# The convolutions' inverse row norms computed on GpSimd with a maximum and a power

## The diff under test

The guard (a maximum with 1e-24), the square root on ScalarE and four steps on VectorE are taken out for the convolutions' norms. In their place GpSimd takes the maximum and raises it to the power -0.5, in the slot called "nrm", ahead of its mov_lo of that slot's loop. The layer norms keep their steps. ScalarE's squares of the next use of a set now wait for the inverse norm of the last one instead of for its guard.

```diff
@@ -116,8 +116,6 @@
         self.put("hT_hi", (f, g), self.later(s, 3), last)
         self.put("hT_lo", (f, g), self.later(s, 3), last)
         self.put("sq", (f, g), self.later(s, 4), last)
-        self.put("guard", (f, g), self.later(s, 5), last)
-        self.put("root", (f, g), self.later(s, 6), last)
         self.put("nrm", (f, g), self.later(s, 6), last)
         free = NT * (p - 1)
         self.put("sta_hi", (f, g), max(self.later(s, 6), free), NT * p - 1)
@@ -213,10 +211,11 @@
         bn6 = [sb(f"bn6_{i}", [P, NT, 6]) for i in range(2)]
         mean = [sb(f"mean{i}", [P, NT, 3]) for i in range(2)]
         nbias = [sb(f"nbias{i}", [P, NT]) for i in range(2)]
-        ssum = [sb(f"ssum{i}", [P, NT, 2]) for i in range(2)]
-        var, rec, half = ([sb(f"{name}{i}", [P, NT]) for i in range(4)] for name in ("var", "rec", "half"))
-        pair = [sb(f"pair{i}", [P, NT, 2]) for i in range(4)]
+        ssum = [sb(f"ssum{i}", [P, NT]) for i in range(2)]
+        var, rec, half = ([sb(f"{name}{i}", [P, NT]) for i in range(2)] for name in ("var", "rec", "half"))
+        pair = [sb(f"pair{i}", [P, NT, 2]) for i in range(2)]
         rstd = [sb(f"rstd{i}", [P, NT]) for i in range(2)]
+        guarded, power = sb("guarded", [P, NT]), sb("power", [P, NT])
         rnorm = [sb(f"rnorm{i}", [P, NT]) for i in range(4)]
 
         w = [cst[:, i * D:(i + 1) * D] for i in range(3)]
@@ -262,11 +261,13 @@
         mean_done = by_set("mean_done", 2)
         nbias_done = by_set("nbias_done", 2)
         sq_done = sem("sq_done")
-        var_done = by_set("var_done")
-        root_done = by_set("root_done")
-        rec_done = by_set("rec_done")
-        est_done = by_set("est_done")
-        half_done = by_set("half_done")
+        var_done = by_set("var_done", 2)
+        root_done = by_set("root_done", 2)
+        rec_done = by_set("rec_done", 2)
+        est_done = by_set("est_done", 2)
+        half_done = by_set("half_done", 2)
+        guard_done = sem("guard_done")
+        power_set = sem("power_set")
         r_done = by_set("r_done")
         rdeg_done = sem("rdeg_done")
 
@@ -521,8 +522,7 @@
                     .then_inc(nbias_done[i], 1)
 
             for i in range(2):
-                nc.vector.memset(mean[i][:, :, 2:3], LN_EPS)
-                nc.vector.memset(ssum[i][:, :, 1:2], NORM_EPS * NORM_EPS).then_inc(eps_set, 1)
+                nc.vector.memset(mean[i][:, :, 2:3], LN_EPS).then_inc(eps_set, 1)
             dve.wait_ge(eps_set, 2)
             for s in range(plan.first, plan.end):
                 if 0 <= s + HI_AHEAD < SLOTS and is_cos(s + HI_AHEAD):
@@ -593,15 +593,6 @@
                         nc.vector.tensor_tensor(tiles(ht_lo[i][:, cols]), stage[:, ts, :],
                                                 tiles(ht_hi[i][:, cols]).bitcast(F32), ALU.subtract)\
                             .then_inc(stage_read[h], 1)
-                for f, g in plan.due("guard", s):
-                    i, n = norm_of(f, g)
-                    dve.wait_ge(sq_done, 2 * plan.nth("sq", (f, g)) + 2)
-                    nc.vector.tensor_reduce(var[2 + i][:, :], ssum[i][:, :, :], AX, ALU.max)\
-                        .then_inc(var_done[2 + i], 1)
-                for f, g in plan.due("nrm", s):
-                    i, n = norm_of(f, g)
-                    inverse_root(2 + i, n, rnorm[plan.cos_index[f, g] % 4])
-
                 for h, step in enumerate(["E_bn", "E_bn2"]):
                     for g in plan.due(step, s):
                         statistics(0, plan.nth(step, g), h, x_sb[g % 2], [x_in[g % 2]] * 2, 16 * (g // 2 + 1))
@@ -712,7 +703,7 @@
                 for f, g in plan.due("sq", s):
                     i, n = norm_of(f, g)
                     if n > 0:
-                        act.wait_ge(var_done[2 + i], n)
+                        act.wait_ge(r_done[2 + i], n)
                     act.wait_ge(stage_read[1], made(f, g))
                     for h, ts, _ in HALVES:
                         done = 2 * plan.nth("sq", (f, g)) + h
@@ -720,11 +711,8 @@
                             act.wait_ge(sq_done, done)
                         for t in range(NT)[ts]:
                             a = nc.scalar.activation(squares[:, t % HT, :], val[i][:, t, :], ACT.Square,
-                                                     accum_out=ssum[i][:, t, 0:1])
+                                                     accum_out=ssum[i][:, t:t + 1])
                         a.then_inc(sq_done, 1)
-                for f, g in plan.due("root", s):
-                    i, n = norm_of(f, g)
-                    half_root(2 + i, n)
                 for f, g in plan.due("sta_hi", s):
                     p = plan.pos[f, g]
                     if p > 1:
@@ -761,7 +749,18 @@
                                             mov_hi[:, s % RING_HI, cols].bitcast(F32), ALU.subtract)\
                         .then_inc(lo_pool, 1)
 
+            nc.gpsimd.memset(power[:, :], -0.5).then_inc(power_set, 1)
+            pool.wait_ge(power_set, 1)
             for s in range(plan.first, plan.end):
+                for f, g in plan.due("nrm", s):
+
+                    i, n = norm_of(f, g)
+                    pool.wait_ge(sq_done, 2 * plan.nth("sq", (f, g)) + 2)
+                    nc.gpsimd.tensor_scalar(guarded[:, :], ssum[i][:, :], NORM_EPS * NORM_EPS, None, ALU.max)\
+                        .then_inc(guard_done, 1)
+                    pool.wait_ge(guard_done, plan.cos_index[f, g] + 1)
+                    nc.gpsimd.tensor_tensor(rnorm[plan.cos_index[f, g] % 4][:, :], guarded[:, :], power[:, :],
+                                            ALU.pow).then_inc(r_done[2 + i], 1)
                 if 0 <= s + LO_AHEAD < SLOTS and not lo_on_dve(s + LO_AHEAD):
                     low_part(s + LO_AHEAD)
                 for f, g in plan.due("sta_lo", s):
```

## The program it belongs to

```python
def _adapt_conv(h, edge_weight, W, b, is_last):
    h = h @ W + b
    norm = jnp.linalg.norm(h, axis=-1, keepdims=True)
    nh = h / jnp.maximum(norm, EPS)                  # EPS = 1e-12
    cos = jnp.einsum('bij,bkj->bik', nh, nh)
    ew = edge_weight * cos
    h = jnp.einsum('bpq,bqc->bpc', ew, h)
    if not is_last:
        h = jax.nn.relu(h)
    return h

h = jnp.maximum(_layernorm(x), 0.0)
x = x + _L0_gnn_ref(h, adj, adj, W, b)               # relu([h, adj^T h / degree] W^T + b)
h = jnp.maximum(_layernorm(x), 0.0)
x = x + _L1_gnn_ref(h, adj, W0, b0, W1, b1, W2, b2)  # three _adapt_conv
```

## The kernel as it stood

| | before |
|---|---|
| median of 3 runs | 812.14 us |
| profiled execution: time, span | 811.21 us, 809.4 us |
| busy: TensorE, VectorE, ScalarE, GpSimd | 752.9, 564.1, 509.6, 578.3 us |
| chain that ended last: TensorE, VectorE, ScalarE, GpSimd | 68%, 13%, 10%, 3% |
| mov_lo on GpSimd, L760 | 384 times, 1310 ns each |
| sta_lo on GpSimd, L772, of val | 48 times, 1458 ns each |
| squares on ScalarE, L722 | 192 times, 300 ns each and 190 ns to read the sum |
| granted TensorE clock, mean | 0.986 |

### Its profile

How to read it: one execution, slowest core, us unless ns; L and a number is a source line. 1 busy time by engine, 2 the same in 40 slices (tenths; PEclk the granted TensorE clock), 3 DMA queues, 4 the chain that set the end, 5 groups by cost and what they waited for, 6 DMA issues and landing times.

```text
span 809.4 us, 11770 instructions
## 1 busy us (share of the span) xinstructions
PE 752.9 (93%) x3712; PEld 618.0 (76%) x3712; DVE 564.1 (70%) x1284; ACT 509.6 (63%) x1273; POOL 578.3 (71%) x452
## 2 busy tenths in 40 slices
PE   4958779999899999999999999999989999999997
PEld 3746668887678788888687788888777878888885
DVE  5746556778878666586968775676887966666663
ACT  6743546576785666577767554667678556565562
POOL 1206378893846888897474979988383888889986
PEclk9978999999999999999999999999999999999999
DMA  9980300004453360001643542000454320000001
GB/s 342 326 325 1 130 1 1 1 2 155 161 178 104 104 235 1 1 0 57 210 150 107 181 139 95 1 1 1 159 206 131 108 101 27 0 1 2 1 1 52
DMA packets 34254, 76.91 MB, mean 95 GB/s; under 512 B 1296, under 2 KB 17680, under 8 KB 34192
## 3 DMA queue, kind: packets, MB, share of 16 engines
q1 hardware_dynamic: 34192, 76.16, 27.2%
HBM read 71.96 MB, written 4.19 MB: 94 GB/s over the span
## 4 chain that ended last, share of the span: by engine, by line
PE 68%; DVE 13%; ACT 10%; issue 5%; POOL 3%; DMA 1%; POOLq 0%; ACTq 0%; DVEq 0%
PE gram L370 24%; PE ysum L392 21%; PE ysum L401 11%; PE stage L417 8%; PE stage L419 4%; DVE ew L475 3%; POOL mov_lo L760 2%; ACT mov_hi L638 2%; ACT squares L722 2%; ACT val L656 2%; DVE stage L553 2%; ACT h_sb L656 1%; DVE bn L492 1%; DVE mov_lo L484 1%; DVE pair L508 1%
## 5 line engine op out<-in xcount | busy, mean ns | idle before, releaser
L760 POOL TENSOR_TENSOR mov_lo<-ew,mov_hi 128x512 fp32r<-128x512 f32 x384 | 489.4, 1310 | 175.4 <-ACT mov_hi L638 155.4
L475 DVE SCALAR_TENSOR_TENSOR ew<-gram,rnorm,adjt_sb 128x512 f32<-128x512 f32 x384 | 268.2, 743 | 128.6 <-PE gram L370 110.4
L638 ACT ACTIVATE mov_hi<-ew 128x512 fp32r<-128x512 f32 x384 | 224.7, 629 | 177.2 <-DVE ew L475 117.0
L392 PE MATMUL ysum<-mov_hi,sta_hi 128*128 128x512 f32 x512 | 174.1, 411 | 11.8 <-POOL sta_lo L772 6.5
L392 PE MATMUL ysum<-mov_hi,sta_lo 128*128 128x512 f32 x512 | 164.4, 392 | 0.0
L401 PE MATMUL ysum<-mov_lo,sta_hi 128*128 128x512 f32 x512 | 159.0, 393 | 2.0 <-DVE mov_lo L484 1.3
L370 PE MATMUL gram<-ht_lo,ht_hi 128*128 128x512 f32 x384 | 126.7, 391 | 0.0
L370 PE MATMUL gram<-ht_hi,ht_lo 128*128 128x512 f32 x384 | 123.5, 393 | 1.8 <-DVE ew L475 1.7
L370 PE MATMUL gram<-ht_hi 128*128 128x512 f32 x384 | 122.8, 391 | 0.0
L392 PEld LDWEIGHTS ysum<-mov_hi,sta_hi 128*128 128x128 f32 x512 | 91.1, 190 | 36.7 <-issue 23.9
L401 PEld LDWEIGHTS ysum<-mov_lo,sta_hi 128*128 128x128 f32 x512 | 95.5, 188 | 28.4 <-POOL mov_lo L760 4.5
(11 more groups left out here) (43 smaller groups left out, 623.4 us busy)
## 6 DMA issues: line engine op xcount, KB each, us to landing
adj_sb<-in_adj SPq DMA_DIRECT2D x32, 1024.0 KB, 5.3
adjt_sb<-in_adj_t SPq DMA_DIRECT2D x32, 1024.0 KB, 4.9
x_sb<-in_x SPq DMA_DIRECT2D x8, 512.0 KB, 6.2
out<-x_sb SPq DMA_DIRECT2D x8, 512.0 KB, 3.2
cst<-in_consts SPq DMA_DIRECT2D x1, 640.0 KB, 5.1
```

Source lines behind the costliest of these rows:

```text
L392: mm = nc.tensor.matmul(ysum[:, part], sta[:, q * P:(q + 1) * P], mov_hi[:, s % RING_HI, part], start=(q == 0 and sta is hi), stop=False)
L475: nc.vector.scalar_tensor_tensor(out=ew[:, c % RING_EW, cols], in0=gram[:, c % 2, cols], scalar=rnorm[plan.cos_index[f, g] % 4][:, q:q + 1 ...
L638: nc.scalar.activation(mov_hi[:, s % RING_HI, cols], ew[:, c % RING_EW, cols], ACT.Copy)\
L760: nc.gpsimd.tensor_tensor(mov_lo[:, s % RING_LO, cols], ew[:, c % RING_EW, cols], mov_hi[:, s % RING_HI, cols].bitcast(F32), ALU.subtract)\
```

## Timing with the edit

Run time went up by 11.1%.

The changed kernel takes 905.58 us (median of 4 runs, 900.43 to 907.02) against 812.13 us: a ratio of 1.1113, 95% interval 1.1022 to 1.1204. Forecast were 852 us, 836 to 868. The profiled execution spans 903.8 us, 94.4 more than before. One later profiled execution, that of the kernel with the two operations behind mov_lo, took longer than its own other runs, so only phases of its trace without the slow VectorE step that is told at the end are read.

What follows compares the result with a forecast made beforehand. The prediction took TensorE as the bound, with GpSimd just ahead of it: 812 us plus 45 us of stalls, less 5 us saved in sum phases, gives 852 us, range 836 to 868.

Steps and rivals of the forecast that it cites:

- TensorE is the bound and GpSimd runs just ahead of it: TensorE is 93% busy; in a convolution phase GpSimd's slot 7 ends at 782.24, TensorE loads for it at 782.27.
- the wait for the squares pushes mov_lo by 2 us before any operation: In convolution phases, mov_lo of slot 5 starts after the squares at 774.0, not 770.76; slot 7 ends 784.2, not 782.24.
- the guard and the power cost about 0.8 us together (0.2 to 2.6): Two new GpSimd operations ahead of slot 5's mov_lo: 0.2 to 2.6 us together, estimated 0.8, no row giving their price.
- a phase loses just the length of its stall, 45 us in all: TensorE stalls 2.8 us (2.2 to 4.6) in each of sixteen convolution phases preparing another convolution, 45 us in all.
- the operations' time adds to that of the wait: In GpSimd's program, the two operations follow the wait: slot 7 ends at 784.2 plus their time, a 2.8 us TensorE stall.
- the removal brings about 5 us, in the sum phases: Few sum phases gain 1 to 2 us each, about 5 in all, from steps taken off VectorE and ScalarE.
- GpSimd's own waits swallow the stall, the way to not slower: GpSimd's waits, 0.79 and 1.34 us a phase, absorb the stall: about 807 us; within 2% 0.08, faster 0.04.

## Review

### Why the prediction held in direction and missed in size

**Main cause.** The new GpSimd steps stand, in program order, ahead of a mov_lo that TensorE needs, and wait there for ScalarE's squares. The wait is 3.92 us, and GpSimd's idle time in that stretch was 0.79 and 1.34 us, so TensorE stalls in each of the sixteen convolution phases (a phase is one convolution of one graph, some 25 us) in which another graph's convolution is prepared, and behind 14 of the sixteen stalls its clock falls to half. In the second convolution of graph 4 (24.74 us before, 30.91 after) the parts are measured. The wait alone, with nothing computed on GpSimd, costs 1.70 us (kernel at 1.031 of before). The two operations add their own length, 1.96 us from the guard's start to the next mov_lo. That makes 3.66; with redundant matmuls that kept TensorE at work through most of the wait, and its clock at 1.00, the phase lost 3.64 (28.38 us). The rest of its 6.17 us, 2.5, is the half clock. Sixteen such phases lose 82.5 of the 94.4 us of span: some 59 are the stall (16 x 3.66), some 24 the half clock, and with the redundant matmuls in 13 of them the 82.5 fell to 60.9.

**That TensorE is the bound and GpSimd runs just ahead of it:** right. The stall came where it was forecast, at the halves of mov_lo for the phase's last tile of 128 rows (2.24 and 0.72 us; before, the matmuls did not wait there).

**That the wait for the squares pushes mov_lo by 2 us before any operation:** right in mechanism; with the wait alone the phase grew by 1.70 us.

**That the guard and the power cost about 0.8 us together (0.2 to 2.6):** mis-sized. They take 0.245 and 1.667 us, 1.96 us with the gap between. The stall is then 3.66 us a phase in place of 2.8, and 16 x 3.66 = 59 us, less 5, gives about 866 us: inside the stated 836 to 868. The stated range is also narrower than its own terms: sixteen stalls of 4.6 us, less 5, would give 881.

**That a phase loses just the length of its stall, 45 us in all:** this is the step that failed. The sixteen phases lost 82.5 us; some 14 of the 38 us above the forecast are the longer stall, and some 24 the clock, which the forecast had at nothing. The trace after shows the granted clock at 0.50 (1.2 GHz) from within the stall until some 5 us after matmuls resume, where before the change those phases stood at 1.00 (2.4 GHz). The mean granted clock fell from 0.986 to 0.936, that is, 46.5 us of clock time more lost ((1 - 0.936) x 903.8 less (1 - 0.986) x 809.4), not all of which costs time, as TensorE waits in part of it. With 13 of the sixteen waits filled it was 0.974, and the kernel took 886.48 us. The kernel before has such stretches too, in its first 100 us, at 45 to 56, 69 to 76 and 93 to 97; the prediction read only the mean of 0.986. The Trainium skill, "TensorE: Matmul & The Clock Gate", Part 1, says that the array's clock gate has an idle level of half the rate and a busy one, and nothing between: by that, the trace agrees, with 0.50 and 1.00.

**That the operations' time adds to that of the wait:** right, as 1.70 and 1.96 us make the 3.64 that was measured at full clock. But each by itself costs less than it does here: the operations alone, placed behind mov_lo so that they delay only the next one, cost 1.17 us in that phase. By the rows, the same idle time of GpSimd (1.34 us for mov_hi) takes in part of each, and it can be used once. The wait alone drops the clock behind none of the sixteen stalls, the operations alone behind three, those ahead of a sum phase, and both together behind 14. Each of the two kernels with one part alone is at 1.031 of before.

**That the removal brings about 5 us, in the sum phases:** near in size, by luck, and not in that place. Without any inverse norms the kernel is at 0.9921 of before, some 6.5 us, but the six sum phases behind the first two are unchanged to 0.01 us. Three third convolutions are 0.7 us shorter each; the first three phases are 4.0 us shorter in sum, but 3.0 shorter too in the kernel that keeps all steps and only adds the wait, so what the rest is due to stays open. In the changed kernel nothing of it is left: outside of the sixteen phases it is 11.7 us slower. Three sum phases are 1.7 us slower each; they open at half clock, for some 4 us, behind the stall of the phase ahead, and with the wait alone, at full clock, they were unchanged.

**That GpSimd's own waits swallow the stall, the way to not slower:** did not happen; 0.79 and 1.34 us of them took in part of the 3.92 us, as above.

### What to carry to other kernels

Before a step goes to an engine with idle time, look at what stands behind it in that engine's program: a wait for another engine holds up everything that follows, and an idle share of 29%, as GpSimd's here, helps only where the idle time lies at that place. Here the same two operations cost 94 us ahead of mov_lo and about 25 behind it. Price a stall of TensorE by more than its length: see in the trace whether the granted clock falls behind it. Two small delays that apart leave the clock alone in most phases (1.70 and 1.17 us in the phase read here) can together make one that does not.

### What the runs showed that was not expected

Eight redundant matmuls in each of 13 phases made the changed kernel 19 us faster (905.58 to 886.48), since they ran where TensorE stood still and kept its clock at 1.00.

A step of VectorE on 8 elements a partition, which takes 0.17 us at its shortest, can last 4.4 us. The layer norm's `pair` step in the kernel without inverse norms, and GpSimd beside it:

```profile
452.36 0.20 DVE L507 RECIPROCAL rec<-pair 128x8 f32<-128x8 f32 x1
452.59 4.36 DVE L509 SCALAR_TENSOR_TENSOR pair<-rec,var 128x8 f32<-128x8 f32 x1
456.99 0.17 DVE L513 TENSOR_REDUCE half<-pair 128x8 f32<-128x16 f32 x1
```

```profile
449.40 7.53 POOL L746 TENSOR_TENSOR mov_lo<-ew,mov_hi 128x512 fp32r<-128x512 f32 x6
```

It ends as GpSimd's run of six mov_lo does (456.93). Its phase is 5.7 us longer than before, and falls to half clock as well. The longest such step is 1.1 us in the trace before, and 4.4 to 5.2 us in the other five, in one to four phases each, so a part of what single executions differ by can be such events. The Trainium skill, "SBUF — State Buffer", section "Who interferes with whom", says that a VectorE instruction with two SBUF inputs contends with a GpSimd instruction that reads SBUF, and that the loser is blocked. This trace is in line with it, and if this is such a block, it lasted over several GpSimd instructions of 1.3 us each. That this is the cause was not tried by a run of its own.
